# Value products one step later and ahead of the last score round, another row-group order where the layer changes, and masks made in the first block

**Profile.** How to read it: one execution, slowest core, us unless ns; L and a number is a source line. 1 busy time by engine, 2 the same in 40 slices (tenths; PEclk the granted TensorE clock), 3 DMA queues, 4 the chain that set the end, 5 groups by cost and what they waited for, 6 DMA issues and landing times. The chain is left out here.

```text
span 2460.4 us, 42741 instructions
## 1 busy us (share of the span) xinstructions
PE 2218.1 (90%) x16776; PEld 1464.4 (60%) x16776; DVE 1500.3 (61%) x1933; ACT 1050.1 (43%) x1900; POOL 255.3 (10%) x217
## 2 busy tenths in 40 slices
PE   3798785999999999999999999999977899999999
PEld 3677664555555555554555544555556788888887
DVE  4877872777777777777777723666516433443443
ACT  3343331366666666666666623555641111110110
POOL 1533440000000000000000000000000111111111
PEclk9898887699999999999999956999989899999999
DMA  4343537033333333333333522352054000000001
GB/s 168 137 171 146 191 141 145 9 44 45 45 45 45 45 45 45 45 45 45 45 45 45 110 53 45 71 111 62 8 206 162 27 26 26 26 26 26 26 1 68
DMA packets 96584, 173.41 MB, mean 70 GB/s; under 512 B 31674, under 2 KB 44474, under 8 KB 95434
## 3 DMA queue, kind: packets, MB, share of 16 engines
q1 hardware_dynamic: 96420, 171.10, 29.0%
HBM read 108.17 MB, written 60.85 MB: 69 GB/s over the span
## 5 line engine op out<-in xcount | busy, mean ns | idle before, releaser
L1123 ACT ACTIVATE att_probs<-att_scores_t 128x512 f32<-128x512 f32 x1440 | 787.4, 600 | 567.5 <-PE att_scores_t L1050 348.3
L987 PE MATMUL att_scores<-att_k_stack,att_q_stack 48*128 48x512 f32 (+5 forms) x1920 | 729.2, 427 | 47.4 <-DMA att_future_halves<-att_future_b 25.6
L1037 PE MATMUL att_scores_t<-att_q_stack,att_k_stack 50*128 50x512 f32 (+5 forms) x1920 | 739.7, 429 | 32.9 <-ACT att_probs L1123 32.6
L1160 DVE TENSOR_REDUCE att_neg_tops<-att_scores 128x2 f32<-128x1024 f32 x480 | 567.9, 1222 | 205.7 <-PE att_scores L987 136.9
L1037 PEld LDWEIGHTS att_scores_t<-att_q_stack,att_k_stack 50*128 50x128 f32 (+1 forms) x1920 | 356.6, 191 | 327.6 <-ACT att_probs L1123 207.5
L1163 DVE TENSOR_REDUCE att_neg_tops<-att_scores 128x8 f32<-128x1024 f32 x240 | 293.3, 1225 | 207.1 <-PE att_scores L1000 203.9
L987 PEld LDWEIGHTS att_scores<-att_k_stack,att_q_stack 48*128 48x128 f32 (+1 forms) x1920 | 361.2, 194 | 91.4 <-DVE att_neg_tops L1163 28.6
L1077 PE MATMUL att_out<-att_probs,att_v_stack 128*32 128x512 f32 (+3 forms) x3840 | 396.2, 508 | 0.0
L1635 PE MATMUL ps_gate_up<-ht_all,win 128*128 128x512 f32 x1536 | 366.1, 391 | 15.9 <-DVE win L1711 15.9
L1635 PEld LDWEIGHTS ps_gate_up<-ht_all,win 128*128 128x128 f32 x1536 | 289.9, 189 | 76.5 <-issue 16.2
L1050 PE MATMUL att_scores_t<-att_future_halves,att_ident_halves 64*128 64x128 bf16 x2048 | 301.9, 225 | 0.0
(11 more groups left out here) (135 smaller groups left out, 1927.4 us busy)
## 6 DMA issues: line engine op xcount, KB each, us to landing
q_parts<-q_parts SPq DMA_DIRECT2D x48, 512.0 KB, 2.7
att_q_stack<-q_parts SPq DMA_DIRECT2D x192, 128.0 KB
k_parts<-q_parts SPq DMA_DIRECT2D x24, 512.0 KB, 3.0
att_k_stack<-k_parts SPq DMA_DIRECT2D x192, 64.0 KB
att_q_stack<-q_parts SPq DMA_DIRECT2D x24, 512.0 KB
att_k_stack<-k_parts SPq DMA_DIRECT2D x24, 512.0 KB
h_parts<-ht SPq DMA_DIRECT2D x16, 512.0 KB, 3.3
ht_all<-h_parts SPq DMA_DIRECT2D x2, 4096.0 KB, 24.2
```

What stands on the lines that cost most here:

```text
L987: mm = nc.tensor.matmul(ps_s[:, bank_s + j, to:to + width], q, k, start=True, stop=diagonal is None)
L1037: mm = nc.tensor.matmul(ps_t[:, n % BANKS, to:to + width], k, q, start=True, stop=diagonal is None)
L1123: nc.scalar.activation(probs[:, s % PROBS, map_of(e)], ps_t[:, n % BANKS], ACT.Exp, scale=layer_of(g).scale).then_inc(exped, 1)
L1160: nc.vector.tensor_reduce(tops[:, par, maps, to], ps_s[:, bank:bank + 2], AX.X, ALU.max, negate=True).then_inc(freed, 1)
```

**Old kernel.**

| | before |
|---|---|
| time, median of 3 | 2460.55 us (2458.29 to 2461.34) |
| profiled execution, its own time | 2462.22 us |
| its span | 2460.4 us |
| TensorE matmuls busy | 2218.1 us (90%) |
| VectorE busy | 1500.3 us (61%) |
| ScalarE busy | 1050.1 us (43%) |
| GpSimd busy | 255.3 us (10%) |
| mean granted TensorE clock | 0.944 of full speed |
| 900 to 1200 us: TensorE, VectorE, ScalarE busy | 277.65, 230.33, 199.79 us |

**Task.**

```python
s1 = jnp.einsum('bhqd,bhkd->bhqk', q1, k1) * scale + causal
s2 = jnp.einsum('bhqd,bhkd->bhqk', q2, k2) * scale + causal
a1 = jax.nn.softmax(s1.astype(jnp.float32), axis=-1).astype(q1.dtype)
a2 = jax.nn.softmax(s2.astype(jnp.float32), axis=-1).astype(q1.dtype)
lam_full = lam1 - lam2 + LAMBDA_INIT
aw = a1 - lam_full * a2
attn = jnp.einsum('bhqk,bhkd->bhqd', aw, v) * (1.0 - LAMBDA_INIT)
...
scores = jnp.einsum('bqhd,bkhd->bhqk', q, k) / np.sqrt(HD).astype(np.float32)
scores = jnp.where(causal, scores, jnp.finfo(scores.dtype).min)
probs = jax.nn.softmax(scores, axis=-1)
out = jnp.einsum('bhqk,bkhd->bqhd', probs, v).reshape(b, s, d)
...
mod = MOD_SCALE * jnp.tanh(attn @ A)
gate_pre = h @ W_in_base.T + mod * (h @ A) @ B
```

**Modification.** The mask tiles are made by GpSimd in the weights block, stored to DRAM and loaded by one DMA at the head of the attention block. `pv(g, k)` stands in body step k, where `pv` of step k+1 stood, and is issued between the third and the fourth round instead of after the fourth; four probability buffers replace three, and the turned-out second half of a group's result moves to the first step of the next group. For the last two steps or so of group 30's scoring and all of group 31's, whose partner `scores` belong to the second layer, `two_beside` issues two `scores_t` in different row halves one after the other, then the two `scores`. Context lines are partly left out.

```diff
@@ -103,6 +107,15 @@
...
                     sp.dma_start(xin[:], ins["x"][0:CH].rearrange("(t p) n -> p t n", p=P)).then_inc(x_loaded, 16)
+            sp.wait_ge(masks_ready, 3)
+            sp.dma_start(masks_dram[:, 0:3], masks[:]).then_inc(masks_stored, 16)
+            for n in range(3):
+                for h in range(2):
+                    for half in range(2):
+                        of = slice(P // 2 * half, P // 2 * (half + 1))
+                        sp.dma_start(masks_dram[P // 2 * h:P // 2 * (h + 1), 3 + 2 * n + half],
+                                     masks[of, n]).then_inc(masks_stored, 16)
+            sp.wait_ge(masks_stored, 16 * 13)
...
@@ -112,6 +125,15 @@
...
             pool.wait_ge(ident_ready, 1)
+            nc.gpsimd.memset(masks[:, 1], 0.0).then_inc(masks_zero, 1)
+            nc.gpsimd.memset(masks[:, 2], 0.0).then_inc(masks_zero, 1)
+            nc.gpsimd.tensor_copy(masks[:, 0], ident[:]).then_inc(masks_ready, 1)
+            pool.wait_ge(masks_zero, 2)
+
+            nc.gpsimd.affine_select(out=masks[:, 1], in_=masks[:, 1], compare_op=ALU.is_ge, fill=NEG,
+                                    base=0, pattern=[[-1, P]], channel_multiplier=1).then_inc(masks_ready, 1)
+            nc.gpsimd.affine_select(out=masks[:, 2], in_=masks[:, 2], compare_op=ALU.is_ge, fill=NEG,
+                                    base=0, pattern=[[1, P]], channel_multiplier=-1).then_inc(masks_ready, 1)
...
@@ -731,16 +753,17 @@
...
 LAST_READ = tuple(max(v for v in range(NS) if any(p[0] == t for p in SUMS[v])) for t in range(NS))
-PROBS = 3
+PROBS = 4
 LAG = 2
+SUM_ROUND = 3
 SLOTS = 2
...
 EARLY = 10
-LAST_OLD_STEP = (UNITS_G - EARLY) // PER_STEP - 1
-OUT0_STEP, ROWS_STEP = LAST_OLD_STEP, LAST_OLD_STEP + 1
+OLD_STEPS = (UNITS_G - EARLY) // PER_STEP
+OUT0_STEP, ROWS_STEP = OLD_STEPS - 1, OLD_STEPS
...
@@ -851,18 +869,18 @@
...
-        def map_of(e):
-
-            return (e + PAIRS) % MAPS
+        def beside_second(g, s):
+
+            last = layers[1].first - 1
+            return g == last or g == last - 1 and s >= OLD_STEPS + LAG
+
+        def map_of(g, s, e):
+
+            return PAIRS * (1 - e % 2) + e // 2 if beside_second(g, s) else (e + PAIRS) % MAPS
...
             g1, s = (g, k + LAG) if k + LAG < NS else (g + 1, k + LAG - NS)
-            return (g1, s) if g1 < GROUPS else None
-
-        def summed_step(g, k):
-
-            g1, s = (g, k + 1) if k + 1 < NS else (g + 1, 0)
             return (g1, s) if g1 < GROUPS else None
...
@@ -927,16 +945,9 @@
...
+            sp.dma_start(masks[:], masks_dram).then_inc(masks_loaded, 16)
             load(0)
             load(1)
-            sp.wait_ge(masks_ready, 3)
-            for h in range(2):
-                rows = slice(P // 2 * h, P // 2 * (h + 1))
-                for a in range(2):
-                    of = slice(P // 2 * a, P // 2 * (a + 1))
-                    sp.dma_start(ident_h[rows, a], ident_b[of]).then_inc(halves_ready, 16)
-                    sp.dma_start(mask_h[rows, a], mask_b[of]).then_inc(halves_ready, 16)
-                    sp.dma_start(future_h[rows, a], future_b[of]).then_inc(halves_ready, 16)
             load(2)
...
@@ -1023,7 +1034,7 @@
...
                 keys, cols = slice(jk * P, (jk + 1) * P), slice(q0, q0 + width)
-                n, m = UNITS_T * g + MAPS * s + e, map_of(e)
+                n, m = UNITS_T * g + MAPS * s + e, map_of(g, s, e)
                 if s == 0 and e == 0 and part == 0:
...
@@ -1044,9 +1055,9 @@
...
                 n, to = UNITS_T * g + MAPS * s + e, STEPS[s][part][4]
-                h = map_of(e) // 2
+                h = map_of(g, s, e) // 2
                 rows = slice(P // 2 * h, P // 2 * (h + 1))
-                left, right = (ident_h[rows, a], future_h[rows, a]) if lay.tiles == 2 else (ident_b[:], future_b[:])
+                left, right = (ident_h[rows, a], future_h[rows, a]) if lay.tiles == 2 else (ident_b, future_b)
                 mm = nc.tensor.matmul(ps_t[:, n % BANKS, to:to + P], left, right, start=False, stop=a == lay.tiles - 1)
...
@@ -1064,6 +1075,17 @@
...
+            def two_beside(step, n, unit):
+
+                for part in range(2):
+                    for j in range(PAIRS):
+                        scores_t(*step, PAIRS * n + j, part)
+                    for a in range(2):
+                        for j in range(PAIRS):
+                            future_masks(*step, PAIRS * n + j, part, a)
+                for j in range(PAIRS):
+                    beside(None, j, unit)
+
             def pv(g, s):
...
@@ -1075,28 +1097,35 @@
...
                         mm = nc.tensor.matmul(ps_o[32 * m:32 * m + 32, HALF - width:HALF],
-                                              vst[:, g % 2, m % lay.kmaps, j, :], probs[:, t % PROBS, m, lo:lo + width],
+                                              vst[:, g % 2, m % lay.kmaps, j, :], probs[:, (NS * g + t) % PROBS, m, lo:lo + width],
                                               start=s in FIRST_SUM and part == 0,
...
                 for k in range(NS):
-                    step, old = scored_step(g, k), summed_step(g, k)
+                    step = scored_step(g, k)
                     for n in range(PER_STEP):
                         unit = unit_at(g, PER_STEP * k + n)
+                        if g and k == 0 and n == PER_STEP - 1:
+                            turn_out(g - 1, 1)
+                        if step and unit and beside_second(*step):
+                            two_beside(step, n, unit)
+                            if n == PER_STEP - 1 and SUM_ROUND < MAPS:
+                                pv(g, k)
+                            continue
                         for j in range(PAIRS):
-                            if k == NS - 1 and n == PER_STEP - 1 and j == 0:
-                                turn_out(g, 1)
+                            if PAIRS * n + j == SUM_ROUND:
+                                pv(g, k)
                             beside(step, PAIRS * n + j, unit)
+                    if SUM_ROUND == MAPS:
+                        pv(g, k)
                     if k == ROWS_STEP and g + 1 < GROUPS:
                         turn_rows(g + 1)
-                    if old:
-                        pv(*old)
                     if k == OUT0_STEP:
...
-            pe.wait_ge(halves_ready, 192)
+            pe.wait_ge(masks_loaded, 16)
             for n in range(UNITS_G):
...
@@ -1107,9 +1136,9 @@
...
                     beside((0, n // PAIRS), PAIRS * (n % PAIRS) + j, (1, EARLY - PAIRS * LAG + n))
-            pv(0, 0)
             for g in range(GROUPS):
                 body(g)
+            turn_out(GROUPS - 1, 1)
...
@@ -1120,7 +1149,7 @@
...
                     act.wait_ge(scored_t, n + 1)
-                    nc.scalar.activation(probs[:, s % PROBS, map_of(e)], ps_t[:, n % BANKS], ACT.Exp,
+                    nc.scalar.activation(probs[:, (NS * g + s) % PROBS, map_of(g, s, e)], ps_t[:, n % BANKS], ACT.Exp,
                                          scale=layer_of(g).scale).then_inc(exped, 1)
...
@@ -1131,13 +1160,14 @@
...
                 for k in range(NS):
-                    if k == LAST_SUM[0]:
+                    if g and k == 0:
+                        read_out(g - 1, 1)
+                    if k == LAST_SUM[0] + 1:
                         read_out(g, 0)
-                    if k == NS - 1:
-                        read_out(g, 1)
                     step = scored_step(g, k)
...
                         exp(*step)
+            read_out(GROUPS - 1, 1)
...
@@ -1227,9 +1257,9 @@
...
                     for n in range(PER_STEP):
-                        if k == NS - 1 and n == PER_STEP - 1:
-                            divide(g, 1, reciprocals(g, 1))
-                            difference(g, 1)
+                        if g and k == 0 and n == PER_STEP - 1:
+                            divide(g - 1, 1, reciprocals(g - 1, 1))
+                            difference(g - 1, 1)
                         unit = unit_at(g, PER_STEP * k + n)
```

More of the change, by code:

```diff
@@ L60, in f32, with weights_block @@
     return ap.bitcast(F32)
-def weights_block(nc, ins, w0, w1, wp, ident, xin, x_loaded):
+def weights_block(nc, ins, w0, w1, wp, ident, masks_dram, xin, x_loaded):
     with ExitStack() as ctx:
@@ L78, in weights_block @@
         a = sb("a_rows", [P, KT, RK])
+        masks = sb("masks", [P, 3, P], BF16)
         woa = sb("woa_heads", [P, KT, P // D1, RK])
@@ L85, in weights_block @@
         woa_zeroed = sem("woa_zeroed")
+        masks_zero = sem("masks_zero")
+        masks_ready = sem("masks_ready")
+        masks_stored = sem("masks_stored")
         ident_zeroed = sem("ident_zeroed")
@@ L758, in __init__, with attention_block @@
         self.q_scr, self.k_scr, self.v, self.out = q_scr, k_scr, v, out
-def attention_block(nc, layers, ones_rows, neg_lambda, ident):
+def attention_block(nc, layers, ones_rows, neg_lambda, ident, masks_dram):
     GROUPS = layers[1].first + layers[1].groups
@@ L802, in attention_block @@
```

(16 more changed lines are left out.)

**Effect.** Run time went up by 2.4%.

The changed kernel takes 2519.91 us (median of 4, 2513.05 to 2528.45) against 2460.95 us for the kernel before beside it (2458.29 to 2469.27): a ratio of 1.0235, 95% interval 1.0191 to 1.0279. It is slower by about 59 us; the interval lies wholly above 1 and leaves open whether the loss is over 2%. The profiled execution itself took 2528.45 us, the slowest of the four, with a span of 2526.6 us.

A forecast was written before the change was run, and what follows sets the result against it. TensorE was taken to set the pace in the attention stage, 31.0 us per group of nine steps. The terms summed as 2460.5 + 130 + 10 - 68 - 8 = 2524 us, range 2425 to 2585 us.

The forecast's parts named there:

- The mechanism of the loss: Attention steps: the slot completes only after the fourth round, so TensorE waits about 1.0 us for VectorE in each unmasked step.
- What the forecast called waiting: First-layer groups: TensorE waiting for VectorE's reductions, 5.9 us a group against 1.7 us of waits before.
- The net size: First-layer groups: 4.2 us net loss a group, 130 us over 31 groups.
- its single waits: TensorE waiting for VectorE: about 1.0 us per unmasked step, 0.5 per one-mask step, about 1.0 once more at the transposes.
- the wait for ScalarE ahead of the fourth round: Four unmasked steps of nine: about 0.4 us each, covered by the value product, worth about 1.7 us a group.
- The second layer: Groups of the second layer: 10 us lost in all.
- The gain at the layer change: Twelve steps where the layer changes: clock stays at 1.0 with scores_t paired, some 50 us instead of 118, 68 saved.
- a falling clock: Layer change: if the clock falls despite the pairing, only some 10 us are saved.
- the early start that was forecast: Head of the attention stage: first scores begin once the first load has landed, about 8 us sooner.

**Why the prediction was right.**

The forecast was slower, 2524 us in a range of 2425 to 2585 us; the kernel took 2519.9 us. The main cause of the loss is the place of the value product between the third and the fourth round. Moving it there alone, in the kernel before, brought the time from 2465.5 to 2605.1 us; putting it back behind the fourth round in the changed kernel brought 2519.9 down to 2362.1 us.

**The mechanism of the loss held.** The forecast said that a slot of two score maps would be completed only by the fourth round, with two rounds left before its next use, which is less than a reduction of 1.18 us needs; TensorE would wait for VectorE, 1.0 us. In the trace after, a fourth round starts at 1013.74 us, VectorE reduces that slot from 1014.31 to about 1015.5, and the scores that need it start at 1015.59. The forecast had them due 0.8 us after the start of the fourth round, here at about 1014.54, so they were 1.05 us late. A step without a mask takes 3.27 us from product to product where it took 2.67. With reductions over half the columns, 0.69 us each, and the product left in its new place, a group fell from 34.65 to 30.40 us (one run). So the place does not cost by itself, only together with the length of the reduction.

**What the forecast called waiting is mostly lost overlap.** TensorE stood idle for only 0.44 us a group more than before (2.76 against 2.32 us); its busy time grew by 3.3 us. In the third round of the step the two score products used to run at once, 0.43 us for both. Now one runs alone and the other, which waits for its slot, runs alone after it, 1.09 us together, of which 0.17 us is idle. An engine's idle time would have hidden this loss; the length of the step shows it.

**The net size was near, its parts were not.** The forecast put 5.9 us of new waits in a group against 1.7 us of waits for ScalarE that would go, 4.2 us net, 130 us in 31 groups (its single waits, four of 1.0 us, two of 0.5 and one of 1.0, add up to 6.0); 3.71 us was measured (34.65 less 30.94), or 103.7 us over 28 groups, which over 31 would be 115. One step failed: that the change covers the wait for ScalarE ahead of the fourth round. It does not: four rounds still run in a row between two products, with three banks of `scores_t`. The wait only moved to the third round: it stands at 1014.93 us in the trace after, 0.22 us of idle engine, as at 1015.56 before, 0.20 us. From 900 to 1200 us the weight loads' waits for ScalarE ahead of these products stayed (53.7 and 54.1 us), while the part in which TensorE is wholly idle fell from 10.1 to 4.7 us. In the third round the wait for ScalarE ends within the longer one for VectorE and adds nothing to it, so that an unmasked step lost 0.60 us net, what the forecast's 1.0 of new wait less 0.4 covered gives. Four such steps make 2.4 us of the 3.71; the other five and the transposes lost some 1.3 us, where the forecast had 1.8. Placing the product between the two pairs of rounds left the wait too, and took 2416.9 us, where I had expected 2340; there TensorE waits besides for ScalarE's copy of the sum (0.72 us once a group) and for slots around the transposes (0.43 and 0.70 us).

**The second layer was mis-sized.** The forecast gave its groups 10 us in all; six of them took 237.0 us instead of 219.1, 17.9 us more. The product's place alone, on the kernel before, made those six groups 237.3 us. The forecast had not worked this term out from rows of that layer. At the same 3.0 us a group all eight would lose 24 us, an estimate. The two errors have opposite signs: 115 and 24 us make 139, where the forecast had 130 and 10. That the total came within 5 us is in part luck.

**The gain at the layer change held.** 68 us were forecast; the stretch went from 139.3 to 73.5 us, 65.8 less, with a granted clock of 1.00 throughout in place of a mean of 0.61. As an estimate from these rows, 139.3 us at a mean of 0.61 would be 85 us at 1.00, TensorE being busy nearly all of it; so some 54 us come from the clock and some 12 from running two products at once, where the forecast had 10 for a falling clock. With the pairing taken out of the changed kernel the clock fell to 0.50 again, the stretch took 146.3 us and the kernel 2594.0 us. With the pairing alone, on the kernel before, the stretch took 70.5 us and the kernel 2393.9 against 2465.5 us. So the pairing makes the gain and needs nothing else of the change. The Trainium skill, page "TensorE: Matmul & The Clock Gate", Part 1 under "What's actually happening", says that the gate follows how busy TensorE has been recently. This trace has the engine busy 5.00 of 5.00 us in the window in which the clock fell, so the busy column alone does not tell the two orders apart; what differed is that two products in separate halves of the rows no longer ran at once. That this is what the clock follows is argued, not shown: no run changed it apart from the rest of the order. Taking turns alone does not lose the clock, for in the second layer products of 98 and 96 rows follow one another and it stays at 1.00 (1531 to 1790 us of the kernel before); in the stretch in which it fell, the turns were of 50 and 96 rows.

**The early masks gave the early start that was forecast, and the profiled execution lost it again.** The first score came 10 us sooner (408.2 against 418.4 us; 8 were forecast), but in the profiled execution the clock reached 1.00 only near 501 us instead of near 470, and the head up to the end of group 1 was 13.3 us longer. Nothing in the change's instructions explains the late clock: the kernel without the pairing issues the same instructions up to group 30, and in its profiled execution the clock rose near 462 us and the head took 129.1 us against 142.3. That 129.1 is no shorter than the 129.0 before has a cause of its own, the product's place, which costs in the head's two groups as well: moved alone, on the kernel before, it made the head 135.7 us, 6.7 more. With the product behind its four rounds and the masks early the head took 122.3 us, 6.7 less. These are single executions. The four times of the changed kernel spread over 15 us, and the profiled one is the slowest of them; this head can account for the difference between its +66 and the medians' +59 us. How much of the 10 us the early masks keep on average was not measured, and they were not tried alone.

**What of the change pays.** With the product behind its four rounds the same kernel takes 2362.1 us, 4.1% under the kernel before. About 72 us of that is the pairing, going by that part alone. A first-layer group is 0.6 us shorter; by the traces, since the product now goes out ahead of the transpose of the row maxima, for which TensorE used to wait 0.95 us with the product still behind it, and its idle time fell from 2.3 to 1.0 us a group. That part was not tried by itself; the fourth buffer, the later transposes and the lag of two steps changed with it.

**What to carry to other kernels.**

When independent work is moved to fill a wait, look at what it splits: here it delayed the completion of a shared slot, and the consumer's 1.2 us then fell just ahead of the slot's next use. Look for the loss in the length of a step, not in idle time alone: a wait can also part two products that ran at once, and then the engine counts as busy. A wait caused by a ring of three banks is not covered by moving work among four rounds in a row; count how many entries of the ring are taken between two breaks. Where two phases with different row layouts overlap, look at the granted clock there first: here an order that keeps two half-height products side by side was worth 2.9% of this kernel with no work removed.

**What the runs showed of the hardware.**

The granted clock fell to 0.50 without TensorE going idle: in the kernel before the profile has it busy in 5.00 of 5.00 us from 1410 us on, and the clock stood at 0.50 from about 1415.4 to 1528 us, but for some 3 us at 1.00 from 1504 us on. It fell too when the pairing was taken out of the changed kernel. With the pairing, in the changed kernel and alone on the kernel before, the mean over the whole stretch was 1.00, although TensorE was idle there now and then (0.30 us at 1527 us of the kernel after).

The moment at which the clock rises at the head of the stage differs between executions of the same instructions up to there: near 501 us in the changed kernel, near 462 us in the one without the pairing, 13 us of time. A difference of that size between two profiles is not to be read as an effect of a change ahead of it.
